# Top-k selection by counting: six rounds of 5, 5 and 6 bits per half key, compares in three pieces

**Profiler page.** The page is one execution under the profiler, slowest core; times in us unless marked ns, Lnnn a source line. Parts: engine busy times, 40 slices in busy tenths (PEclk is TensorE's granted clock), DMA queues, the critical chain, the costliest instruction groups (busy, mean ns, idle before and its releaser), DMA issues.

```text
span 215.2 us, 3992 instructions; the slowest of 8 cores (210.2 to 215.2 us)
## 1 busy us (share of the span) xinstructions
PE 168.8 (78%) x1421; PEld 124.1 (58%) x1421; DVE 123.2 (57%) x392; ACT 92.4 (43%) x258; POOL 68.9 (32%) x94
## 2 busy tenths in 40 slices
PE   0138599998999999999999999999545974484471
PEld 0023377885877777888778778888333133333320
DVE  1565865599999999995515140600475028617623
ACT  2121644386796867868762655555200024010000
POOL 0431734368788888794412221000000000000000
PEclk9999856699999999999999999999955896555557
DMA  4995910000000000000000002999999800000002
GB/s 105 247 286 157 300 70 2 3 2 0 3 0 5 0 5 0 2 3 0 3 0 0 0 3 69 318 282 357 329 289 332 285 25 0 5 0 0 3 0 97
DMA packets 11379, 19.28 MB, mean 90 GB/s; under 512 B 1840, under 2 KB 8416, under 8 KB 10976
## 3 DMA queue, kind: packets, MB, share of 16 engines
q1 hardware_dynamic: 11216, 19.04, 28.0%
q10 hardware_dynamic: 144, 0.00, 0.0%
HBM read 18.51 MB, written 0.52 MB: 88 GB/s over the span
## 4 chain that ended last, share of the span: by engine, by line
PE 63%; DVE 17%; issue 7%; SPq 4%; DMA 4%; POOL 1%; ACT 1%; DVEq 0%; POOLq 0%
PE ps_f L762 25%; PE ps_o L762 13%; PE ps_s L762 10%; PE ps_qk L762 5%; DVE reached L1394 4%; DMA wg_raw<-wg 4%; PE ps_v L762 4%; PE ps_t L826 3%; PE ps_qk L826 2%; DVE flags L1418 2%; DVE silu_qk L1331 1%; DVE xh L1109 1%; SPq L459 1%; PE ps_t L762 1%; SPq L457 1%
## 5 line engine op out<-in xcount | busy, mean ns | idle before, releaser
L627 ACT ACTIVATE ps_f<-ps_f 128x512 f32<-128x512 f32 x32 | 18.7, 584 | 23.3 <-PE ps_f L762 23.3
L762 PE MATMUL ps_f<-reached,ones_b 128*128 128x15 bf16 x320 | 12.7, 176 | 17.8 <-DVE reached L1394 17.7
L762 PE MATMUL ps_f<-h_hi,pat_hi 128*128 128x512 f32 x64 | 25.7, 402 | 0.0
L762 PE MATMUL ps_f<-h_hi,pat_lo 128*128 128x512 f32 x64 | 25.0, 391 | 0.0
L762 PE MATMUL ps_f<-h_lo,pat_hi 128*128 128x512 f32 x64 | 25.0, 390 | 0.0
L513 POOL TENSOR_TENSOR rstd<-var_eps,nhalf 128x1 f32<-128x1 f32 x24 | 14.0, 601 | 29.9 <-DVE var_eps L1104 29.9
L762 PEld LDWEIGHTS ps_f<-reached,ones_b 128*128 128x128 bf16 x320 | 10.6, 104 | 20.7 <-DVE reached L1394 20.7
L762 PE MATMUL ps_s<-q_bd,keo 128*128 128x256 f32 x64 | 17.7, 425 | 0.0
L1109 DVE TENSOR_SCALAR xh<-x_all,moments,rstd 128x256 f32<-128x256 f32 x16 | 13.2, 825 | 3.7 <-POOL rstd L513 3.7
L762 PEld LDWEIGHTS ps_s<-q_bd,keo 128*128 128x128 f32 x64 | 12.6, 207 | 2.7 <-issue 0.2
L762 PEld LDWEIGHTS ps_f<-h_hi,pat_lo 128*128 128x128 f32 x64 | 12.0, 188 | 2.6
(11 more groups left out here) (198 smaller groups left out, 386.6 us busy)
## 6 DMA issues: line engine op xcount, KB each, us to landing
wp_sb<-wp_t SPq DMA_DIRECT2D x2, 4096.0 KB, 23.5
pat_raw<-pat_t SPq DMA_DIRECT2D x1, 2048.0 KB, 9.9
outpat_sb<-outpat SPq DMA_DIRECT2D x1, 2048.0 KB, 17.4
wmod_sb<-wmod SPq DMA_DIRECT2D x1, 1024.0 KB, 11.7
wout_sb<-wout_t SPq DMA_DIRECT2D x1, 1024.0 KB, 15.8
x_all<-x SPq DMA_DIRECT2D x1, 896.0 KB, 9.6
wmod_sb<-wmod SPq DMA_DIRECT2D x1, 512.0 KB, 6.4
pv_sb<-pv SPq DMA_DIRECT2D x1, 512.0 KB, 12.3
```

The lines of the kernel that those rows point to most:

```text
L627: act.activation(ps_f[n % 2][:, :], ps_f[n % 2][:, :], ACT.Gelu, accum_out=acc[:, b, j, half:half + 1]).then_inc(gelu_done, 1)
L762: return pe.matmul(out_ap, lhsT, rhs, start=start, stop=stop, skip_group_check=True)
```

**Timings so far.**

| quantity | before |
|---|---|
| time, median of 3 runs | 217.03 us |
| span of the profiled execution (core 3, slowest of 8) | 215.2 us |
| spans of the 8 cores | 210.2 to 215.2 us |
| TensorE, VectorE, ScalarE, GpSimd busy | 78%, 57%, 43%, 32% |
| chain that ended last: TensorE, VectorE, issue | 63%, 17%, 7% |
| of it in `reached` (L1394), in `flags` (L1418) | 4%, 2% |
| selection 0, first compare to `masked` | 153.67 to 165.46 us |
| selection 1 | 177.60 to 187.53 us |
| selection 2 | 194.32 to 206.12 us |
| granted TensorE clock, 153 to 165, 165 to 176, 176 to 186, 194 to 206 us | 0.58, 0.83, 0.64, 0.50 |

**Task.**

```python
input_acts_seq = gelu(einsum('bsd,nd->bsn', x, input_patterns)).mean(axis=1)      # 2048
top_input_acts, top_input_idx = top_k(input_acts_seq, 256)
input_repr = zeros((B, 2048)).at[brow, top_input_idx].set(top_input_acts)
process_acts = gelu(einsum('bn,pn->bp', input_repr, process_input_weights))       # 1024
top_process_acts, top_process_idx = top_k(process_acts, 128)
aggregated_value = einsum('bk,bkd->bd', softmax(top_process_acts), process_values[top_process_idx])
output_acts_seq = gelu(einsum('bd,od->bo', aggregated_value, output_input_weights))   # 2048
top_output_acts, top_output_idx = top_k(output_acts_seq, 256)
out_per_seq = einsum('bk,bkm->bm', top_output_acts, output_patterns[top_output_idx])
```

**Change tried.** Each half key is settled in three rounds of 5, 5 and 6 bits (31, 31 and 63 levels) in place of four rounds of 4 bits (15 levels), and the compares of a round come in three pieces in place of two (a quarter, three eighths and three eighths of the columns). The level tables become flat, 250 values per partition each in place of 120, and `reached` is laid out anew for each round's count of levels.

```diff
-DIGIT = 4
-LEVELS = (1 << DIGIT) - 1
-ROUNDS = 32 // DIGIT
 HALF = 16
+DIGITS = (5, 5, 6)
+LEVELS = [(1 << d) - 1 for d in DIGITS + DIGITS]
+HALF_ROUNDS = len(DIGITS)
+ROUNDS = 2 * HALF_ROUNDS
+AT_LEVEL = [sum(LEVELS[:i]) for i in range(ROUNDS + 1)]
...
-        PIECES = [0, 5, 8]
+        PIECES = [0, 2, 5, 8]
...
-                            last = mm(ps_f[n % 2][:, 0:LEVELS], ones_b[:], reached[:, j, :], j == 0, j == J - 1)
+                            last = mm(ps_f[n % 2][:, 0:LEVELS[i]], ones_b[:], reached[:, j * LEVELS[i]:(j + 1) * LEVELS[i]],
+                                      j == 0, j == J - 1)
...
-                        shape = (P, js.stop - js.start, LEVELS)
-                        dve.scalar_tensor_tensor(out=reached[:, js, :], in0=rest[:, js].unsqueeze(2).broadcast_to(shape),
-                                                 scalar=below, in1=levels[:, i:i + 1, :].broadcast_to(shape),
+                        shape = (P, js.stop - js.start, LEVELS[i])
+                        at = slice(AT_LEVEL[i], AT_LEVEL[i + 1])
+                        hits = reached[:, js.start * LEVELS[i]:js.stop * LEVELS[i]].rearrange("p (j l) -> p j l", l=LEVELS[i])
+                        dve.scalar_tensor_tensor(out=hits, in0=rest[:, js].unsqueeze(2).broadcast_to(shape),
+                                                 scalar=below, in1=levels[:, at].unsqueeze(1).broadcast_to(shape),
                                                  op0=ALU.subtract, op1=ALU.is_ge).then_inc(reached_ready, 1)
...
-                    dve.scalar_tensor_tensor(out=flags[:], in0=ps_f[n % 2][:, 0:LEVELS], scalar=float(K), in1=units[:, i, :],
+                    dve.scalar_tensor_tensor(out=flags[:, 0:LEVELS[i]], in0=ps_f[n % 2][:, 0:LEVELS[i]], scalar=float(K),
+                                             in1=units[:, AT_LEVEL[i]:AT_LEVEL[i + 1]],
                                              op0=ALU.is_ge, op1=ALU.mult, accum_out=delta[:, i % 2:i % 2 + 1]).then_inc(delta_ready, 1)
```

More of the change, by code:

```diff
@@ L54 @@
 ATTN_KIB = 133
-DIGIT = 4
-LEVELS = (1 << DIGIT) - 1
-ROUNDS = 32 // DIGIT
 HALF = 16
+DIGITS = (5, 5, 6)
[3 more added lines that the diff above has]
+AT_LEVEL = [sum(LEVELS[:i]) for i in range(ROUNDS + 1)]
 PAT_STEPS = range(4, 10)
-HALF_ROUNDS = HALF // DIGIT
 MROWS = 96
@@ L218, in adaln_program @@
         upper_b = place("upper_b", [P, P], BF16)
-        levels = place("levels", [P, ROUNDS, LEVELS])
-        units = place("units", [P, ROUNDS, LEVELS])
+        levels = place("levels", [P, AT_LEVEL[ROUNDS]])
+        units = place("units", [P, AT_LEVEL[ROUNDS]])
         sums = place("sums", [P, JIN])
@@ L235, in adaln_program @@
         delta = place("delta", [P, 2])
-        reached = place("reached", [P, JIN, LEVELS], BF16)
-        flags = place("flags", [P, LEVELS])
+        reached = place("reached", [P, JIN * max(LEVELS)], BF16)
+        flags = place("flags", [P, max(LEVELS)])
         part = place("part", [P, NPROC])
@@ L483, in _ @@
             sp.dma_start(upper_f[:], upper_c).then_inc(tail_set, 16)
-            sp.dma_start(levels[:], levels_c.rearrange("p (r l) -> p r l", l=LEVELS)).then_inc(tail_set, 16)
-            sp.dma_start(units[:], units_c.rearrange("p (r l) -> p r l", l=LEVELS)).then_inc(tail_set, 16)
+            sp.dma_start(levels[:], levels_c).then_inc(tail_set, 16)
+            sp.dma_start(units[:], units_c).then_inc(tail_set, 16)
             wp_rows = wp_t.rearrange("(j p) n -> p j n", p=P)
@@ L1424, in select @@
                         dve.wait_ge(key_lo_ready, r + 1)
-                        dve.scalar_tensor_tensor(out=resid[:, 0, 0:J], in0=resid[:, 0, 0:J], scalar=delta[:, i % 2:i % 2 + 1],
+                        half = resid[:, HALF_ROUNDS % 2, 0:J]
+                        dve.scalar_tensor_tensor(out=half, in0=half, scalar=delta[:, i % 2:i % 2 + 1],
                                                  in1=key_lo[:, 0:J], op0=ALU.subtract, op1=ALU.add).then_inc(resid_ready, 1)
@@ L1506, in constants @@
     even = (p // HD % 2 == 0).astype(np.float32)
-    steps = np.array([2.0 ** (top - DIGIT * (i + 1)) for top in (2 * HALF, HALF) for i in range(HALF_ROUNDS)])
-    unit = np.repeat(steps[:, None], LEVELS, axis=1).astype(np.float32)
-    digits = (unit * np.arange(1, LEVELS + 1)).astype(np.float32)
+    steps = [2.0 ** (top - sum(DIGITS[:i + 1])) for top in (2 * HALF, HALF) for i in range(HALF_ROUNDS)]
+    unit = np.concatenate([np.full(n, s) for s, n in zip(steps, LEVELS)]).astype(np.float32)
+    digits = np.concatenate([s * np.arange(1, n + 1) for s, n in zip(steps, LEVELS)]).astype(np.float32)
     return {
```

**Forecast.** The closed loop of VectorE compares and TensorE counts in the selections was taken to set the end. Two large selections losing about 0.7 us each and the small one gaining 0.2 us gave +1.2 us: 218.2 us, range 216.8 to 219.9.

**After the run.** The kernel now needs 1.1% more time.

The kernel takes 219.18 us (median of 4 runs, 218.26 to 220.22) against 216.42 us before (4 runs, 215.56 to 217.44). The ratio is 1.0112, 95% interval 1.0061 to 1.0163: slower by about 1.1%, or 1.3 to 3.5 us. A few executions are in a slower state and are left out of the ratios; the one trace of such an execution is that of the kernel with six rounds of 15 levels.

The account below looks back on a forecast made before the run.

Parts of the forecast that it names:

- The closed loop: Three selections at the kernel's end: VectorE compares and TensorE counts alternate, so nearly every saving or cost moves the end.
- Cost of an element and of a piece: VectorE compares: 1.08 ns per element, about 0.13 us per further piece; 1.01 and 1.56 us at 16 columns.
- The counting behind the last piece: Last six TensorE matmuls of a round: about 0.35 us at 31 columns, 0.46 us at 63, then 0.26 us behind.
- The small selection: Selection with 8 columns: 4.05 against 4.1 us per half and a stall gone, so it gains 0.2 us.
- the stall beside the softmax maximum: In the selection with 8 columns: it goes, as part of that selection's 0.2 us gain.
- The rival: Product behind the first selection: TensorE's clock rises 3 us later, some 1.5 us more, 219.7 us; no separate chance given.

**Why the prediction was right in its direction, and small by half.**

The prediction was 218.2 us, a change of +1.2 us from 217.03 us, with 216.8 to 219.9 us as its range; it gave a change within 1% a chance of 0.78, and slower by over 1% 0.18. Measured were 219.18 us and a ratio of 1.0112 (1.0061 to 1.0163). The time lies in the range, but the change was about twice the size forecast: the likeliest case, within 1%, is not the measured one, though the interval reaches into it. The kernel before, measured again, took 216.42 us; counted from there the forecast would have been 217.6 us, so that the time looks closer to the forecast than the change was.

The main cause is the third piece of the compares. It costs 0.13 us of VectorE in every round that subtracts `delta`, the digit just found, and the earlier start that it gives TensorE buys nothing. With the third piece alone taken back, the kernel took 217.1 us, 1.0009 of before; with the third piece alone added to the kernel before, it took 219.1 us, 1.0080 of before. The digits, which look like the larger change, nearly cancel. The sum in the three selections, of differences between traces:

| part | how it was measured | us |
|---|---|---|
| two rounds fewer | six rounds of 15 levels against eight, two pieces | -7.18 |
| 31 and 63 levels in place of 15 | six rounds, wide against narrow, two pieces | +7.45 |
| third piece | three pieces against two, wide levels | +1.71 |
| sum in the selections | | +1.98 |
| VectorE's pause ahead of `agg` | values stage, after against before | +0.38 |

VectorE pauses once in the tail, for no wait that the profile shows (see the values stage below). This pause stood inside the selections in the kernels with two pieces (0.2 us each) and outside them in the changed kernel. So the third piece by itself is rather 1.9 us than 1.7, and the pause's own share is 0.15 us rather than 0.38; the total is the same.

Point by point:

- **The closed loop.** It was said that the selections stand alone and that a saving or cost there moves the end. For costs this held: 2.36 us more in these stages, 2.4 us (1.12% of 216.42) more in the kernel. For savings it holds only in part: with six rounds of 15 levels in place of eight, 7.18 us were taken out of the selections and the kernel gained 2.0%, about 4.4 us; in its trace the fold waited up to 5.0 us for a late load.
- **Cost of an element and of a piece.** 1.08 ns per element and 0.13 us per further piece gave 1.01 and 1.56 us of compares; measured were 0.99 and 1.53 us. These terms, which carry the result, were right. A further piece cost 0.13 us with 15 levels and with 31, whatever its size. The Trainium skill (VectorE: DVE Perf Modes, section "The TRN2 errata") says that VectorE's operations reading SBUF are slower than specified by a fixed cost per instruction and not by a factor, and gives the engine 0.96 GHz. The traces agree in that the cost of a piece is fixed; one element a cycle at that clock would be 1.04 ns, an estimate from the page's figure, beside the 1.08 ns of the traces.
- **The counting behind the last piece.** This is the step that was mis-sized. The time from the end of the last compare to the end of the count was put at 0.35 us for 31 levels and 0.46 us for 63; the trace has 0.41 and 0.56 us, and the step over the flags behind a 63-level round took 0.30 us where 0.26 was assumed. That makes rounds of 1.67 and 2.39 us out of the predicted 1.62 and 2.30, twice per selection: +0.96 us in each large selection against +0.7. With the counting matmuls cut to 15 columns, which leaves the other levels uncounted, the selections became 1.0 us shorter, 0.40 us of it in each large one; the step from 0.35 to 0.46 us, twice in a selection, had given the width 0.2 us there. The ends of matmuls are modelled in the profile, so how the miss divides between the count and the flags behind it is less sure than its sum.
- **The small selection.** A gain of 0.2 us was forecast, a loss of 0.06 us came. Its halves were put at 4.05 us and took 4.29 and 4.17, for the same reason as above and because the stall beside the softmax maximum, which was to go, stayed: the round there took 1.43 us where a plain one took 1.33, against 1.15 and 1.03 us before. The halves before were put at 4.1 us; the second took 4.02 us without the pause. That pause of 0.22 us (next point) lay at the end of this selection before, and so flattered the change.
- **The values stage.** It was not in the sum, and it grew by 0.38 us. VectorE pauses once in the tail at a fixed place in its program, and the change, with fewer instructions, moved that place onto the wait ahead of `agg`, the product that divides the values by the softmax sum. With 15 more VectorE instructions put in far ahead of the selections, the 0.37 us was gone again and the selections were unchanged.
- **The rival.** A later rise of TensorE's clock in the process product was named as the way to 219.7 us. The stage did take 9.53 us in the mean of the cores after against 9.13 before, with the clock at 0.70 where it was long and 0.83 where it was short. But both kinds of core occur in both kernels, and the changed kernel with 15 more VectorE instructions had a mean of 9.26 us with selections of the same length. The stretch at the half clock that begins around selection 0 lasted 17.1 us in place of 13.7 on four of 8 cores after the change and on three with the 15 instructions; it did so on one core with the third piece taken back and on one with the third piece alone, on two with narrow counts, and on none before. That hints at the rival, and one execution of each kernel does not decide it. The mean span of a core is nearly accounted for without it. Over all executions used it grew by 0.5 us with the third piece taken back, by 1.7 us with the third piece alone, by 1.3 us with narrow counts and by 2.1 us with the 15 instructions; the selections and the values stage grew by 0.3, 1.6, 1.3 and 2.0 us. The slowest core of that last kernel lost 3.4 us (2.6 to 4.3), and what the rest is stays open, the clock being one candidate.

**What to carry to other kernels.**

In a loop that closes over two engines, splitting the producer's work pays only while the consumer is the later one: compare the end of the last piece plus the consumer's share of it with the consumer's total after the first piece. Here the producer was already the later one at 31 and 63 levels with two pieces, so the third cost its full fixed price in every round; at 15 levels and 16 columns 0.05 us of its 0.13 was hidden. And weigh fewer rounds against wider rounds with both terms measured: over the three selections they cancelled here to 0.3 us in 7.

**What the runs showed of the hardware.**

VectorE pauses once in the tail of these kernels, at nearly the same place in its program. Counted in VectorE's records from the start, 325 stand ahead of the pause in the kernel before, 327 in the changed kernel, and 326 with two pieces, although this falls in three different stages (end of selection 1, values stage, first round of selection 2) at 185.7, 189.5 and 192.1 us. It cost 0.22 us where the next instruction was due at once, 0.37 us ahead of `agg`, and in two kernels, the one before with three pieces and the changed one with 15 more instructions, no pause shows. Counted with VectorE's semaphore records too, which the views leave out, it is the same number in all five kernels that show the pause, on all 8 cores: 443. This is the kernel before, core 1, at the end of selection 1:

```profile
185.62 0.08 DVE L1418 DVE_READ_ACCUMULATOR flags<-ps_f,units 128x1 f32 x1
185.96 0.23 DVE L1431 TENSOR_SCALAR equal<-resid,delta 128x8 bf16<-128x8 f32 x1 [0.26 <-DVE flags L1418]
```

Some 0.6 us behind the end of the pause a packet of instructions moves on a DMA queue that is otherwise idle in the tail. DMA of the kernel before, core 1, 186.4 to 186.8 us (queue, packets, MB, share):

```profile
q14 instruction: 1, 0.01, 9.3%
```

and of the kernel after, core 1, 190.3 to 190.7 us:

```profile
q14 instruction: 1, 0.01, 7.1%
```

In both kernels it is the only packet of that queue behind 165 us. With 15 more VectorE instructions it came ahead of `agg` (188.18 us) and not behind it; core 1, 183.8 to 184.2 us:

```profile
q14 instruction: 1, 0.01, 6.5%
```

That the pause hangs on the place in the program is shown by this kernel. That it is the crossing into a newly loaded block of instructions fits these packets, which move with it, but is only argued here.

The second surprise is how stable all this is: the length of a selection agrees within 0.1 us over the cores of one execution, in every kernel, while spans of whole cores scatter by 5 us and more. A change worth 1% was better read from the stages than from the time.
